# One-at-a-time table writes for the last two token batches of an attention and mixture-of-experts kernel

## The diff under test

Ahead of each table write of a batch after batch 5, GpSimd waits until all earlier writes counted by `table_rest` have landed. Each landed write adds 16 to that semaphore, and batch 5 contributes the first eight writes. So each of the sixteen writes of batches 6 and 7 waits for its direct predecessor. Number, size, order and contents of the DMAs stay.

```diff
             def write_slots(b, t):
                 for k in range(2):
+                    if b > FIRST:
+                        g.wait_ge(table_rest, 16 * (2 * T * (b - FIRST) + 2 * t + k))
                     g.indirect_dma_start(out=table, out_offset=bass.IndirectOffsetOnAxis(ap=slot_i[:, b, k, t:t + 1], axis=0),
                                          in_=pay[:, b, t, k, :], in_offset=None).then_inc(table_first if b < FIRST else table_rest, 16)
```

## What the kernel has to compute

```python
# attention layer, per batch: the norms of Q and K run over tokens
Q = x @ Wq.T + bq;  K = x @ Wk.T + bk;  V = x @ Wv.T + bv
Q, K = transpose(l2_norm(Q)), l2_norm(K)
x1 = x + layernorm(attention(layernorm(x)))
# expert layer, over all 4096 tokens
flat = layernorm(x1)
probs = softmax(flat @ gate_W)
topk_w, topk_idx = top_k(probs, 2)          # two experts per token
combine = one_hot(topk_idx) * topk_w / sum(topk_w)
out = 0.5 * gelu(flat @ shared_W + shared_b)
for e in range(8):
    out += combine[:, e] * (gelu(flat @ W1[e] + b1[e]) @ W2[e] + b2[e])
return x1 + layernorm(out) * gamma + beta   # inner and outer norms simplified
```

## Baseline

| Item | Value |
|---|---|
| Median of 3 runs | 690.03 us (689.83 to 693.2) |
| Profiled execution | 692.58 us, span 690.8 us |
| TensorE matmul busy | 593.8 us, 86% of the span |
| VectorE busy | 465.4 us, 67% |
| ScalarE busy | 443.7 us, 64% |
| GpSimd busy | 314.0 us, 45% |
| Table writes, line 797 | 64, mean 1035 ns on GpSimd |
| Mean granted clock of TensorE | 0.956 of full speed |

### Profiler output for the unedited kernel

The page is one execution under the profiler, slowest core; times in us unless marked ns, Lnnn a source line. Parts: engine busy times, 40 slices in busy tenths (PEclk is TensorE's granted clock), DMA queues, the critical chain, the costliest instruction groups (busy, mean ns, idle before and its releaser), DMA issues.

```text
span 690.8 us, 16808 instructions
## 1 busy us (share of the span) xinstructions
PE 593.8 (86%) x4903; PEld 512.3 (74%) x4903; DVE 465.4 (67%) x1242; ACT 443.7 (64%) x875; POOL 314.0 (45%) x435
## 2 busy tenths in 40 slices
PE   4778988988887799999999999999999999999300
PEld 3557776776765588888887777888898888988200
DVE  5459999999987664544577677544444445678884
ACT  1647577677755584757565878766575665777653
POOL 4000234533626723477736322334343455764694
PEclk9889999999998999999999999999999999999955
DMA  7635554562255342114104211221211259652566
GB/s 254 205 124 212 184 161 147 185 212 86 72 167 201 93 132 86 40 40 94 39 27 132 86 49 62 71 86 47 79 56 48 56 110 216 122 93 59 110 167 123
DMA packets 45272, 78.25 MB, mean 113 GB/s; under 512 B 16962, under 2 KB 30596, under 8 KB 44804
## 3 DMA queue, kind: packets, MB, share of 16 engines
q1 hardware_dynamic: 33492, 48.19, 21.8%
q0 software_dynamic: 11696, 28.98, 17.7%
HBM read 48.17 MB, written 28.98 MB: 112 GB/s over the span
## 4 chain that ended last, share of the span: by engine, by line
PE 58%; DVE 25%; ACT 6%; issue 6%; POOL 2%; DMA 1%; DVEq 0%; ACTq 0%; POOLq 0%
PE banks L534 15%; PE banks L535 15%; PE banks L536 15%; DVE st L1601 3%; PE banks L1192 2%; DVE W L1747 2%; PE banks L1090 2%; DVE W L1751 2%; ACT X L1514 2%; PE banks L1022 1%; ACT W L1374 1%; DVE zone L1690 1%; PE banks L957 1%; PE banks L1193 1%; DVE zone L1695 1%
## 5 line engine op out<-in xcount | busy, mean ns | idle before, releaser
L1514 ACT ACTIVATE X<-banks,b1T,tab 128x256 f32<-128x256 f32 x256 | 128.8, 552 | 99.8 <-PE banks L536 79.5
L1980 DVE SCALAR_TENSOR_TENSOR stage<-X,tab,stage 128x512 f16<-128x512 f32 (+1 forms) x160 | 109.5, 697 | 118.7 <-ACT stage L1520 113.1
L534 PE MATMUL banks<-W,stage 128*128 x576 | 157.2, 273 | 4.2 <-DVE stage L1980 2.9
L535 PE MATMUL banks<-W,stage 128*128 x576 | 157.1, 273 | 0.0
L536 PE MATMUL banks<-W,stage 128*128 x576 | 157.1, 273 | 0.0
L534 PE MATMUL banks<-X,W 128*128 128x256 f16 x512 | 140.4, 274 | 5.0 <-DVE X L1994 3.9
L535 PE MATMUL banks<-X,W 128*128 128x256 f16 x512 | 140.4, 274 | 0.0
L536 PE MATMUL banks<-X,W 128*128 128x256 f16 x512 | 140.4, 274 | 0.0
L822 POOL DMA_INDIRECT y_rows<-X,tb x72 | 81.1, 1126 | 126.8 <-DVE X L2011 110.5
L1520 ACT ACTIVATE stage<-X,tab 128x512 f16<-128x512 f32 (+1 forms) x160 | 106.9, 677 | 10.7 <-ACT X L1514 6.9
L811 POOL DMA_INDIRECT X<-xf_rows,tb x72 | 74.3, 1032 | 75.1 <-issue 52.5
(11 more groups left out here) (300 smaller groups left out, 1144.2 us busy)
## 6 DMA issues: line engine op xcount, KB each, us to landing
stage<-in_L_ffn_W SPq DMA_DIRECT2D x10, 1024.0 KB, 9.9
W<-in_L_ffn_W SPq DMA_DIRECT2D x6, 1024.0 KB, 7.2
X<-in_L_attn_x SPq DMA_DIRECT2D x8, 512.0 KB, 5.1
out<-X SPq DMA_DIRECT2D x8, 512.0 KB, 4.3
xf_rows<-zone SPq DMA_DIRECT2D x8, 512.0 KB, 4.4
u_rows<-b2b SPq DMA_DIRECT2D x8, 512.0 KB, 4.0
X<-y_rows POOLq DMA_DIRECT2D x8, 512.0 KB, 8.6
away<-W SPq DMA_DIRECT2D x1, 2048.0 KB, 7.4
```

What stands on the lines that cost most here:

```text
L534: pe.matmul(o, lh, rh, start=first, stop=False)
L535: pe.matmul(o, lh, rl, start=False, stop=False)
L1514: a.activation(tile, tile if joint(j) else PS[m][:, r * BT:(r + 1) * BT], ACT.Gelu, bias=b1T[:, bass.ds(e * NH + 2 * m + r, 1)], scale=tab ...
L1980: v.scalar_tensor_tensor(o[1], src, tab[:, 1, bass.ds(e, 1)], o[0], ALU.mult, ALU.subtract).then_inc(h_low, 1)
```

## On the chip

The kernel with the change takes 707.54 us (median of 9 runs, 703.37 to 708.63), and the kernel before beside it 690.35 us. The two medians lie 17.2 us apart. The two profiled spans, 690.8 and 705.2 us, differ by 14.4 us.

A forecast was written before the change was run, and what follows sets the result against it. The prediction took the expert blocks' multiplications as the bound, with GpSimd only having to stay ahead. Twelve waits of 1.7 us lag about 20 us, stalling TensorE about 11 us: 690 plus 11, about 701; predicted 700.5 us (695.0 to 706.0).

The forecast's parts named there:

- the loss arises at block 13: At block 13's transposes: its gather comes about 15 us later, with 4.4 us of slack, so TensorE stalls about 11 us.
- twelve waits cost and four are free: GpSimd's table writes: each group's first follows a long-landed write; the other twelve waits give a lag of about 20 us.
- nothing is given back afterwards: After block 13's stall: all blocks are bound by multiplications, which give nothing back of the about 11 us.
- the row loads of block 13: Issued when the last table write lands, near 375.6 us instead of 360.41 us, about 15 us later.
- Its main rival: Table writes: a wait adds under 0.8 us, twelve under 10 us, absorbed; time stays 690 us (within 0.5%: chance 0.07).
- the slack at block 13: Block 13's gather: tokens landed by about 368.5 us, wanted near 372.9 us, leaving 4.4 us of slack.
- the forecast stall of 11 us: TensorE at block 13: gather about 15 us later, less 4.4 us of slack, gives a stall of about 11 us.
- one wait: Each paying table write on GpSimd: 1.7 us more (1.3 to 2.1), estimated from the landing of block 4's last scatter.
- the earlier gathers: Scatters and gathers before block 13's gather: over 10 us in hand, so they swallow their share of the lag.

## Review

### Why the prediction was wrong

**The main cause of the outcome.** The sixteen waits make GpSimd late, and the tokens of block 13 can't be gathered before the last table write has landed. Twelve waits cost 25.5 us of idle time, 1.83 us each beyond the old gaps and 21.9 us in all. In the profiled runs the last table write ends 20.15 us later (373.65 against 353.50 us), mainly because the run of the changed kernel came to this stretch 1.4 us earlier. From its end to the transposes of block 13 the kernel needs at least 9.7 us (landing, row load, gather) and had 15.9 us before. The 6.2 us between are the room. 20.15 - 6.2 gives 14 us, and the transposes of block 13 did start 13.94 us later (383.33 against 369.39 us), with 321 to 322 us to go in both kernels. With the waits before the last four writes alone, which made the last write 5.1 us late as counted from TensorE's transposes of block 10, a lag inside that room, the kernel took 689.77 us against 690.57 us, no loss. With the waits of batch 7 alone it took 697.18 us and with those of batch 6 alone 697.22 us, 6.1 and 5.6 us slower by their ratios; there the last write was 11.1 and 12.3 us late and the transposes of block 13 5.0 and 6.6 us.

**What held.** The forecast said that the loss arises at block 13, that twelve waits cost and four are free, and that nothing is given back afterwards, and in the main so it was. It put the row loads of block 13 near 375.6 us, and they were issued at 375.62 us. That hit is partly luck: the waits were 1.5 us dearer than forecast, and the profiled run was 1.4 us ahead. Its main rival, a wait of under 0.8 us, did not come: the shortest of the twelve idled 1.41 us, 1.1 us more than the old gap.

**The step that failed: the slack at block 13.** The forecast took 4.4 us between the landing of block 13's tokens and the moment when TensorE wants them, and read that moment (372.9 us) off the copy on VectorE that follows the transposes, at 373.57 us. That copy was late itself. The timeline of VectorE before shows what stood ahead of it:

```profile
371.40 0.18 DVE L1862 CAST ej_i<-zone 128x27 int32<-128x27 f32 x1
372.24 1.42 DVE L1980 SCALAR_TENSOR_TENSOR stage<-X,tab,stage 128x512 f16<-128x512 f32 x2 [0.66 <-issue]
```

VectorE was still computing the experts of the later blocks until 371.58 us, and then two operations of the running block came first. TensorE had run the transposes at 369.39 us, with no wait. In the changed kernel they start 1.9 us after the end of the gather (381.42 to 383.33 us), so in the kernel before the tokens were usable near 368.2 us, and the slack was 1.2 us. These 3.2 us turn the forecast stall of 11 us into the 14 us of the profiled runs.

**A term that was a little too small: one wait.** The forecast had 1.7 us (1.3 to 2.1) for each, taken from the landing of a scatter. The average was 1.83 us, which adds 1.5 us over twelve. The waits are not equal: idle times between 1.41 and 3.08 us stand before the writes. In this stretch the profiled run of the changed kernel was also ahead of that of the kernel before, by 1.4 us at the transposes of block 10 (335.21 against 336.61 us). Over these blocks it therefore lost 15.3 us, close to the 16 us of the ratio. The forecast stall of 11 us with these 3.2 and 1.5 us on top is 15.7 us.

**A second misjudged step that cost little.** The forecast said that the earlier gathers had over 10 us in hand and would swallow their share. The gather of block 12 came 15 us later (358.15 against 343.23 us), which is more than the 11 us it had (in the kernel before it ended at 345.47 us, its tokens were usable 1.9 us later, and TensorE came to them at 358.46 us), and TensorE stalled 4.97 us there. But what is lost there is spent waiting at block 13 otherwise. With that gather moved ahead of the writes the stall at block 12 vanished, the one at block 13 grew from 7.10 to 12.74 us, and the kernel still took 704.01 us, 2% over the kernel before. That this is 2.4 us less than with the change, by the two ratios, goes with the waits, which took 22.7 us in place of 25.5 us there; a few tenths for the stall itself are not ruled out.

**What was not the cause.** TensorE stood idle for 4.97 and 7.10 us, and behind each of these stalls the granted clock was 0.50, the lower level of 1.2 GHz (from 362 to 367 us and from 382 to 388 us); under work it was back at 0.97 from 388 to 395 us. The Trainium skill, "TensorE: Matmul & The Clock Gate", part 1 on the clock gate, says that the clock falls to half after idleness and returns under work; the trace agrees (0.50, then 0.97). With TensorE kept busy by unused products the clock stayed at 1.00, and the kernel took 706.25 us, ratio 1.0242 (1.0203 to 1.0282) against 1.023 with the half clock. The timed runs resolve no gain, and the profiled ones leave at most 2 us.

### What to carry to other kernels

In this kernel, waits on an engine off the critical path were free up to a room, and beyond it each microsecond counted in full. To forecast such a change, sum the added waits up to the last hand-over that a critical engine depends on, and compare the sum with the room: the time that this hand-over has now, less the shortest time that it can take (here 15.9 less 9.7 us). Read the moment at which the data is wanted off the first instruction of the critical engine that uses it (here the transposes on TensorE), never off a later consumer, which may be late for reasons of its own. And on an engine that works without idle time a lag travels: with the waits of batch 6 alone they ended at 331 us and stalled TensorE at 370 us.

### What the runs showed of the hardware

- An indirect write of 128 entries of 16 bytes occupies GpSimd for about 1 us (mean 1.02 us) and lands, where the chain of the changed kernel shows it, 2.2 to 3.8 us after its start (2.17 us for the one at 372.68 us, 3.78 us for the one at 347.42 us). The Trainium skill, "DMA: Bandwidth & Descriptors", in its section on the anatomy of one DMA on the GpSimd path, gives a fixed cost of about 2.0 us for a DMA, most of it the receipt of the write. Only the shortest landings here come near that total; the others took up to 1.8 us more, and no run here splits the time.
- The first write of a group, issued right behind a scatter of 256 rows, took longer in three of four groups: the next write idled 3.04, 1.66, 3.08 and 2.60 us for it, against 1.89 us on average for the other eight. With the gather of block 12 between scatter and writes the third of these was 1.53 us. That the scatters ahead in the queue are the cause was not tried by itself, and it does not explain all: the last write of the second group idled 2.88 us with no scatter right ahead of its predecessor.
